# The second layer norm of an attention and feed-forward block, centred in place before it is scaled

### What is the reference?

```python
# x (4, 512, 512), ctx (4, 512, 256), all float32
def xattn(y, ctx):                       # y: layernorm(x)
    query, key = ctx @ Wq.T + bq, ctx @ Wk.T + bk
    attention = softmax(query @ key^T)   # (512, 512) per batch
    return y @ attention^T

def ffn(y):                              # y: layernorm(x), the second norm
    logits = y @ W_gate.T                # 8 experts, the best 2
    rw = softmax(top_k(logits, 2))
    shared = relu(y @ W_up.T) @ W_down.T
    return shared + sum(rw) * (y @ W_expert)

x = x + xattn(layernorm(x), ctx)         # layernorm: (x - mean) / sqrt(var + 1e-5)
x = x + ffn(layernorm(x))
```

### What does the change do?

ScalarE used to form `y = rstd2 * x2 + shift2` in float32 and then round it to the high part. Now it subtracts the mean from `x2` in place and writes the high part as `x2 * rstd2`, rounded at once; VectorE forms the low part as `x2 * rstd2` less the high part in one operation. The buffer `y` goes away. VectorE makes the negated mean for each tile with one more small operation. GpSimd's shift for each tile goes; one for all four tiles of a batch, `total_shift`, takes its place, and what ScalarE adds back to `x2` later is the first norm's shift and the mean taken out; that step now also waits for the tile's low part.

```diff
--- before.py
+++ after.py
@@ -54,7 +54,6 @@
         attn = sb("attn", [P, KT, 2 * D], PART)
         attnT = sb("attnT", [P, 2 * KT, D], PART)
         x2 = sb("x2", [P, LT, D])
-        y = sb("y", [P, 2, D])
         y_hl = sb("y_hl", [P, LT, 2 * D], PART)
         yT = sb("yT", [P, 2 * KT, L], PART)
         hT_hi = sb("hT_hi", [P, KT, L], PART)
@@ -96,6 +95,7 @@
         mean_var2 = sb("mean_var2", [P, B, LT, 2])
         var2 = sb("var2", [P, B, LT])
         rstd2 = sb("rstd2", [P, B, LT])
+        neg_mean2 = sb("neg_mean2", [P, B, LT])
         shift2 = sb("shift2", [P, B, LT])
         logits = sb("logits", [P, B, LT, E])
         top = sb("top", [P, B, LT, 8])
@@ -138,7 +138,7 @@
         x2_ready, x2_shifted = sem("x2_ready"), sem("x2_shifted")
         stats2_ready, mean2_ready = sem("stats2_ready"), sem("mean2_ready")
         var2_ready, rstd2_ready, shift2_ready = sem("var2_ready"), sem("rstd2_ready"), sem("shift2_ready")
-        y_ready, y_hi_ready, y_split = sem("y_ready"), sem("y_hi_ready"), sem("y_split")
+        x2_centred, y_hi_ready, y_split = sem("x2_centred"), sem("y_hi_ready"), sem("y_split")
         yT_in = [sem(f"yT_in{t}") for t in range(LT)]
         gate_ready, logits_ready, top_ready = sem("gate_ready"), sem("logits_ready"), sem("top_ready")
         top_diff_ready, top_exp_ready, top_sum_ready = (
@@ -471,22 +471,22 @@
                 nc.scalar.mul(attn[:, m, 0:D], ex[:, m, :], row_scale[:, b, m:m + 1]).then_inc(attn_hi_ready, 1)
 
             def norm(b, t):
+
                 n = b * LT + t
-                act.wait_ge(shift2_ready, n + 1)
-                if n >= 2:
-                    act.wait_ge(y_split, n - 1)
-                nc.scalar.activation(y[:, t % 2, :], x2[:, t, :], ACT.Identity, bias=shift2[:, b, t:t + 1],
-                                     scale=rstd2[:, b, t:t + 1]).then_inc(y_ready, 1)
-                act.wait_ge(y_ready, n + 1)
+                act.wait_ge(var2_ready, 2 * n + 2)
+                nc.scalar.activation(x2[:, t, :], x2[:, t, :], ACT.Identity, bias=neg_mean2[:, b, t:t + 1]).then_inc(x2_centred, 1)
+                act.wait_ge(x2_centred, n + 1)
+                act.wait_ge(rstd2_ready, n + 1)
                 if b >= 1:
                     act.wait_ge(yT_in[t], b * 16)
-                nc.scalar.copy(y_hl[:, t, 0:D], y[:, t % 2, :]).then_inc(y_hi_ready, 1)
+                nc.scalar.mul(y_hl[:, t, 0:D], x2[:, t, :], rstd2[:, b, t:t + 1]).then_inc(y_hi_ready, 1)
 
             def shift_x2(b, t):
 
 
-                act.wait_ge(shift1_ready, b + 1)
-                nc.scalar.activation(x2[:, t, :], x2[:, t, :], ACT.Identity, bias=shift1[:, b, t:t + 1]).then_inc(x2_shifted, 1)
+                act.wait_ge(shift2_ready, b + 1)
+                act.wait_ge(y_split, b * LT + t + 1)
+                nc.scalar.activation(x2[:, t, :], x2[:, t, :], ACT.Identity, bias=shift2[:, b, t:t + 1]).then_inc(x2_shifted, 1)
 
             def gate_exp(b):
                 act.wait_ge(top_diff_ready, b + 1)
@@ -639,11 +639,13 @@
                 dve.wait_ge(mean2_ready, n)
                 nc.vector.tensor_scalar(var2[:, b, t:t + 1], mean_var2[:, b, t, 1:2], EPS, None,
                                         ALU.add).then_inc(var2_ready, 1)
+                nc.vector.tensor_scalar(neg_mean2[:, b, t:t + 1], mean_var2[:, b, t, 0:1], -1.0, None,
+                                        ALU.mult).then_inc(var2_ready, 1)
 
             def y_low(b, t):
                 dve.wait_ge(y_hi_ready, b * LT + t + 1)
-                nc.vector.tensor_tensor(y_hl[:, t, D:2 * D], y[:, t % 2, :], y_hl[:, t, 0:D],
-                                        ALU.subtract).then_inc(y_split, 1)
+                nc.vector.scalar_tensor_tensor(out=y_hl[:, t, D:2 * D], in0=x2[:, t, :], scalar=rstd2[:, b, t:t + 1],
+                                               in1=y_hl[:, t, 0:D], op0=ALU.mult, op1=ALU.subtract).then_inc(y_split, 1)
 
             def gate_top(b):
                 dve.wait_ge(gate_ready, b + 1)
@@ -799,11 +801,13 @@
 
             def power2(b, t):
                 n = b * LT + t + 1
-                pool.wait_ge(var2_ready, n)
+                pool.wait_ge(var2_ready, 2 * n - 1)
                 nc.gpsimd.tensor_tensor(rstd2[:, b, t:t + 1], var2[:, b, t:t + 1], minus_half[:, 0:1], ALU.pow).then_inc(rstd2_ready, 1)
-                pool.wait_ge(rstd2_ready, n)
-                nc.gpsimd.tensor_scalar(shift2[:, b, t:t + 1], mean_var2[:, b, t, 0:1], rstd2[:, b, t:t + 1], -1.0,
-                                        ALU.mult, ALU.mult).then_inc(shift2_ready, 1)
+
+            def total_shift(b):
+                pool.wait_ge(shift1_ready, b + 1)
+                pool.wait_ge(var2_ready, 2 * (b * LT + LT))
+                nc.gpsimd.tensor_tensor(shift2[:, b, :], shift1[:, b, :], neg_mean2[:, b, :], ALU.subtract).then_inc(shift2_ready, 1)
 
             def weight_scale(arrived, w, tiles, scaled):
                 pool.wait_ge(arrived, 16)
@@ -829,6 +833,7 @@
             pool.wait_ge(wgate_hi_ready, 1)
             nc.gpsimd.tensor_tensor(wgate_hl[:, :, 1, :], wgate[:], wgate_hl[:, :, 0, :], ALU.subtract).then_inc(wgate_split, 1)
             power2(0, 3)
+            total_shift(0)
             weight_low(wup_hi_ready, wup_lo, wup, wup_hi, range(KT), wup_split)
             weight_scale(wdown_in, wdown, range(KT), wdown_scaled)
             weight_low(wdown_hi_ready, wdown_lo, wdown, wdown_hi, range(KT), wdown_split)
@@ -839,6 +844,7 @@
                     ctx_low(b + 1, range(CT))
                 for t in range(LT):
                     power2(b, t)
+                total_shift(b)
 
 
 def kernel(**inputs):
```

### What did one profiled run look like?

One profiled execution on the slowest core, in us unless ns is written; L12 is line 12 of the kernel. 1 busy time (PEld: TensorE's weight loads), 2 busy tenths in 40 slices (PEclk: granted clock), 3 DMA queues, 4 the chain that ended last, 5 costly groups with the idle time before them and its releaser, 6 DMA issues.

```text
span 208.5 us, 3057 instructions
## 1 busy us (share of the span) xinstructions
PE 201.1 (96%) x1142; PEld 98.2 (47%) x1142; DVE 125.4 (60%) x280; ACT 90.5 (43%) x147; POOL 74.3 (36%) x83
## 2 busy tenths in 40 slices
PE   7899999899889999999999999999999999999994
PEld 2348864354344444454444444454444444544443
DVE  2567789774962478877732387976742675072322
ACT  2488876796600073897200063897200238112000
POOL 1288997995991031204360031203420312000000
PEclk9999999999999999999999999999999999999999
DMA  6999205489235214399612205299002052500022
GB/s 182 361 420 383 118 16 90 80 277 197 56 116 199 87 28 76 61 267 252 150 79 101 101 7 97 50 255 198 3 0 101 2 101 53 151 2 0 3 101 101
DMA packets 34623, 25.65 MB, mean 123 GB/s; under 512 B 30384, under 2 KB 30640, under 8 KB 33200
## 3 DMA queue, kind: packets, MB, share of 16 engines
q1 hardware_dynamic: 34608, 25.45, 44.1%
HBM read 13.91 MB, written 4.19 MB: 87 GB/s over the span
## 4 chain that ended last, share of the span: by engine, by line
PE 73%; DVE 10%; POOL 7%; ACT 4%; DMA 2%; issue 2%; SPq 0%; DVEq 0%; ACTq 0%
PE big L242 23%; PE big L244 23%; PE big L243 23%; POOL wdown L811 3%; POOL wup_lo L816 2%; DVE stats L614 2%; DMA wqk<-in_WqkT 2%; DVE attnT L601 1%; DVE stats L636 1%; DVE x L633 1%; DVE hT_lo L682 1%; ACT xT_hi L439 1%; DVE y_hl L645 1%; ACT ex L455 1%; DVE wqk_lo L698 1%
## 5 line engine op out<-in xcount | busy, mean ns | idle before, releaser
L478 ACT ACTIVATE y<-x,shift,rstd 128x512 f32<-128x512 f32 x16 | 13.0, 813 | 65.3 <-POOL shift L805 65.3
L803 POOL TENSOR_TENSOR rstd<-var,minus_half 128x1 f32<-128x1 f32 x16 | 10.4, 649 | 53.4 <-DVE var L640 53.4
L242 PE MATMUL big<-attnT,xT_hi 128*128 128x512 f16 (+2 forms) x96 | 28.1, 308 | 0.1
L244 PE MATMUL big<-attnT,xT_lo 128*128 128x512 f16 (+2 forms) x96 | 28.1, 308 | 0.0
L243 PE MATMUL big<-attnT,xT_hi 128*128 128x512 f16 (+2 forms) x96 | 28.1, 308 | 0.0
L791 POOL TENSOR_TENSOR xT_lo<-xT_sb,xT_hi 128x1024 f16<-128x1024 f32 x8 | 16.9, 2130 | 28.7 <-ACT xT_hi L439 23.9
L242 PE MATMUL big<-wdown_hi,hT_hi 128*128 128x512 f16 (+1 forms) x68 | 24.9, 366 | 1.4 <-DVE hT_lo L682 1.4
L689 DVE SCALAR_TENSOR_TENSOR base<-big,base 128x512 f32<-128x512 f32 (+1 forms) x17 | 11.2, 659 | 24.7 <-PE big L244 24.7
L242 PE MATMUL big<-wexp_hi,yT 128*128 128x512 f16 x64 | 24.3, 379 | 0.9 <-DMA yT<-y_hl 0.9
L243 PE MATMUL big<-wdown_lo,hT_hi 128*128 128x512 f16 (+1 forms) x68 | 24.9, 366 | 0.0
L244 PE MATMUL big<-wdown_hi,hT_lo 128*128 128x512 f16 (+1 forms) x68 | 24.9, 366 | 0.0
(11 more groups left out here) (107 smaller groups left out, 344.7 us busy)
## 6 DMA issues: line engine op xcount, KB each, us to landing
xT_sb<-in_xT SPq DMA_DIRECT2D x4, 1024.0 KB, 5.3
x_sb<-in_x SPq DMA_DIRECT2D x4, 1024.0 KB, 6.0
out<-base SPq DMA_DIRECT2D x15, 256.0 KB, 2.5
ctx_sb<-in_ctxT SPq DMA_DIRECT2D x4, 512.0 KB, 6.8
wexp<-in_Wexpert SPq DMA_DIRECT2D x1, 1024.0 KB, 12.4
wup<-in_WupT SPq DMA_DIRECT2D x1, 1024.0 KB, 13.1
wdown<-in_WdownT SPq DMA_DIRECT2D x1, 1024.0 KB, 8.1
wqk<-in_WqkT SPq DMA_DIRECT2D x1, 256.0 KB, 3.8
```

The lines of the kernel that those rows point to most:

```text
L242: pe.matmul(bank_out, lhs_hi(k), rhs_hi(k), start=(k == 0), stop=False)
L244: mm = pe.matmul(bank_out, lhs_lo(k), rhs_hi(k), start=False, stop=(k == n - 1))
L478: nc.scalar.activation(y[:, t % 2, :], x2[:, t, :], ACT.Identity, bias=shift2[:, b, t:t + 1], scale=rstd2[:, b, t:t + 1]).then_inc(y_ready, 1)
L803: nc.gpsimd.tensor_tensor(rstd2[:, b, t:t + 1], var2[:, b, t:t + 1], minus_half[:, 0:1], ALU.pow).then_inc(rstd2_ready, 1)
```

### How fast was the old version?

| what | value |
| --- | --- |
| time, median of 3 runs | 210.25 us (210.23 to 210.48) |
| the profiled execution: time, span | 210.55 us, 208.5 us |
| TensorE busy | 201.1 us (96% of the span) |
| VectorE busy | 125.4 us (60%) |
| ScalarE busy | 90.5 us (43%) |
| GpSimd busy | 74.3 us (36%) |
| TensorE's granted clock | 1.0 over the whole span |
| `y` from `x2` (ScalarE, line 478) | 16 times, mean 813 ns |
| low part of `y` (VectorE, line 645) | 16 times, mean 745 ns |
| `rstd2` by power (GpSimd, line 803) | 16 times, mean 649 ns |

### Did it help?

New time over old: 0.9963, so close to no change.

| | before | after |
| --- | --- | --- |
| time, median of 6 runs | 210.39 us (210.23 to 210.54) | 209.55 us (209.43 to 210.08) |
| ratio | | 0.9963, 95% interval 0.995 to 0.9976 |
| span of the profiled execution | 208.5 us | 207.6 us |
| start of the first `down` product | 58.00 us | 57.00 us |
| from there to the end of the span | 150.5 us | 150.6 us |

The kernel is 0.84 us faster. The span up to the first `down` product of batch 0 lost 1.0 us, and everything behind it takes the same time within 0.1 us: later batches gave nothing. Of the 1.0 us, 0.1 us lies ahead of what the change touches: the first residual of batch 0 starts at 24.44 us in this trace and at 24.54 us in the one before.

The account below looks back on a forecast made before the run. TensorE, busy 96% from about 58 us, leaves only batch 0's waits to gain, at most about 2.3 us. Weight work starts 0.7 + 0.5 = 1.2 us earlier; 1.1 us is taken off: 209.15 us, range 208.5 to 209.95.

Parts of the forecast that it names:

- TensorE's own way: TensorE's stretch before the first down product: 0.7 us earlier through earlier `yT` tiles, leaving a wait of about 0.9 us.
- the shift that went: Last tile of batch 0: a shift of all four tiles, about 0.25 us, replaces 0.79 us; 0.5 us gained.
- VectorE's queue: Batch 0: low part, `qk_lo`, residuals 2 and 3 follow tile 0's earlier rounding, less extra operations: 0.7 us earlier.
- Where the gain can lie: Only batch 0, at most about 2.3 us of TensorE waits; later batches gain nothing, as TensorE is full there.
- The start of the weight row: GpSimd's weight work in batch 0 starts 0.7 + 0.5 = 1.2 us earlier, and the first down product with it.
- The way to the other side: Low part's form slows GpSimd's weight work, or later batches lose about 0.2 us each: near 210.7 us; slower 0.04.

### Why was the prediction right in direction, somewhat high in size, and wrong on TensorE's own way?

**The main cause.** The change made the kernel 0.84 us faster (210.39 to 209.55 us) because GpSimd no longer makes a shift for the last tile of batch 0 in front of its row of weight work, and reaches that row sooner. The row (`wup_lo`, the low part of the `up` weights, then scaling `wdown`) led through ScalarE's `wdown_hi` to the `hT` tiles, and TensorE stood for 1.4 us at the first `down` product, until the low part of the last of them (`hT_lo`) was done. `wup_lo` now starts at 35.76 us instead of 36.98, and the product at 57.00 us instead of 58.00, without a wait. Of the 1.22 us, 0.74 us is the shift that went, and the rest is VectorE's queue. With the new order for that one tile alone the kernel took 209.81 us against 210.45 before, in the same series; with the new order for the other three tiles of batch 0 alone it took 210.31 us, within the noise of no change, and its first `down` product started only 0.23 us earlier.

**Where the gain can lie.** The prediction said that only batch 0 can gain, as TensorE is full from 58 us on. That held: from the first `down` product to the end the trace has 150.5 us before and 150.6 us after, at a granted clock of 1.00 in both.

**The start of the weight row.** Predicted 1.2 us earlier, measured 1.22 us, but of two terms that were each off and made up for each other by luck. VectorE's queue moved 0.48 us (the last tile's residual from 33.62 to 33.14 us), where 0.7 us was written; 0.1 us of that was there before the first changed operation. It had been 0.77 us at the residual of tile 2, but then the low part of tile 1 took 1.23 us instead of 1.00. In both kernels it ran beside GpSimd's `wexp_lo`; why it took longer now was not tested. From the start of the last tile's root to `wup_lo` it is 0.67 us instead of 1.41, so 0.74 us came from the shift, where 0.5 us was written. The row itself then took 0.44 us longer in `wup_lo` (5.39 against 4.95 us), partly made up for in the `wdown` scaling (6.42 against 6.73 us), and the last `hT_lo` came 1.09 us earlier (56.76 against 57.85 us). So by this way alone the first `down` product could have started about 1.09 us earlier.

**TensorE's own way: the step that failed.** The prediction had TensorE's earlier stretch, up to the first `down` product, 0.7 us earlier through earlier `yT` tiles, with a wait of 0.9 us left at the first `down` product. The second expert product did come 0.45 us earlier, but the third one, that of tile 2, came 0.59 us later (40.65 against 40.06 us), and no wait was left at all: TensorE itself became the limit, by about 0.09 us. The first `down` product moved 1.0 us where 1.2 us was predicted for it: 0.11 us of the difference is the weight row, and 0.09 us is TensorE's own way. The time moved 0.84 us where 1.1 us was taken off; of the 0.16 us between the trace's 1.0 and this 0.84, 0.1 us can be what that trace was early by ahead of the change. So the wrong step cost little here, but it used up the wait that the prediction had left, and with it any further gain from an earlier weight row. The reason is VectorE's low part of tile 2 (of the normalised `y`), which the prediction did not cost anew. It took 1.69 us, because `wup_lo`, which the change had moved forward, started 0.02 us ahead of it. With `wup_lo` made to wait for it, the same instruction took 0.74 us. The old form of it, a plain subtraction, took 1.68 us when `wup_lo` was 0.03 us ahead, and 0.68 us in the kernel before, where it started 0.02 us ahead of GpSimd's small shift and that took 0.79 us instead of 0.27. So the order of the two starts decides here which of them is long, not the form.

The Trainium skill, page "SBUF — State Buffer", section "Who interferes with whom", says that a VectorE instruction with two SBUF inputs contends with a GpSimd instruction that reads SBUF, as its second input comes through a read interface that both share under an exclusive lock, and that the order of issue, not the shape of the operation, decides who blocks. By that rule the low part waits for the `wup_lo` operation in front of it; the trace agrees roughly, as the low part was 0.95 us longer than by itself, where four such operations of GpSimd (`wdown_lo`, in the same kernel) took 4.51 us, 1.13 us each.

**The way to the other side.** The prediction's strongest rival was that the low part's new form slows GpSimd's weight work, or that extra operations hold up the later batches. The first half is there in size (0.44 us in `wup_lo`), but the form is not the cause. The four `wup_lo` operations took 4.95 us with one low part beside them, in the old form (the kernel before) as in the new one (the changed kernel with `wup_lo` behind the low part of tile 2), and 5.39 us with two, also where one of the two had the old form (the new order for the last tile alone); the second half is not there (150.5 against 150.6 us).

**How far it could go.** Making `wup_lo` wait for the low part freed TensorE (third expert product at 39.70 us) and cost the weight row 0.84 us: 210.13 us. With that wait and one of the four `wup_lo` operations left out, both ways are shorter, the first `down` product starts at 56.21 us, and the time is 208.73 us; that kernel leaves out part of the `up` product. What remains open is an order of the whole work that reaches this; none was tried.

### What carries over to other kernels?

Where two ways meet at one instruction, work out the arrival of both after a change, not only of the one that is late now: here the late one gained 1.09 us, and the other one, about 1.6 us ahead before (TensorE's last expert matmul started at 56.19 us, so that it was ready at about 56.41, and the product started at 58.00), lost 0.6 us and became the limit by about 0.1 us. When a change lets one engine start sooner, look at what then runs beside it: two instructions on VectorE and GpSimd that never overlapped, or did in the other order, need not keep their length. Of a change made sixteen times, one instance may carry most of the gain: test it alone.

### What did the runs show of the hardware?

A VectorE operation of 128x512 with two inputs in SBUF, one float32 and one float16, took 0.68 to 0.75 us in batch 0 when no GpSimd operation of 128x512 ran at its start, and 1.68 to 1.69 us when one of 128x512 had begun 0.02 to 0.03 us earlier. The reverse lengthened a GpSimd operation of 128x1 from 0.27 to 0.79 us in the kernel before, and to 0.77 us with the new order for tiles 0 to 2 alone, where VectorE's low part had begun 0.02 and 0.03 us earlier. A difference of some hundredths of a microsecond in which of the two starts first thus decided whether VectorE lost about 1.0 us or GpSimd about 0.5 us. A VectorE operation of 128x512 with one input in PSUM and one in SBUF (`hT_lo`) took 0.69 us while GpSimd's `wdown_lo` ran, in the kernel before and in the changed one, and 0.68 us without it.
